# Transposes behind the gate products, two PSUM banks for the out products and one for the variance, keys split inside the state-space loop, and the last attention sums inverted in place

## The edit

All parts are independent of each other in the code. In `state_space`:

- the transposes stand behind the gate product in PE's step, and `xt` behind `sg` in DVE's;
- `b_out` is two banks, tile i in bank i % 2; the variance has a bank of its own; a tile waits for the add of the tile before the last;
- `xs` has three buffers in place of four;
- keys are split in pieces of 128 rows x 256 columns, two a round, in steps 2 and 4: SP loads a piece (issued in steps 0 and 3), ACT makes hi, POOL lo, SP stores both one step later. After 16 rounds all 16 tiles are done, so the block's tail and all of `cross_attention` split no keys any more.

In `cross_attention` the last tile skips both DRAM trips: DVE inverts the sums where ACT put them, in two halves of 256 columns, POOL multiplies and adds each half, SP stores each half.

```diff
@@ state_space
-        xs = sb("xs", [P, 4, CHUNK], F32)
+        xs = sb("xs", [P, XS, CHUNK], F32)
+        kpart = sb("kpart", [P, 2, E // 2], F32)
...
-        b_gate, b_turn, b_y, b_out = ps("b_gate"), ps("b_turn"), ps("b_y"), ps("b_out")
+        b_gate, b_turn, b_y, b_out = ps("b_gate"), ps("b_turn"), ps("b_y"), [ps("b_out0"), ps("b_out1")]
-        b_var = b_hs[1][:, 0:NT]
+        b_var = ps("b_var")[:, 0:NT]
-        def out_bank(s, tail):
-            return {3: b_gate, 4: b_turn}.get(s, b_out) if tail else b_out
+        def out_bank(s, i, tail):
+            return {4: b_gate, 5: b_turn}[s] if tail and s > 3 else b_out[i % 2]
...
 sync, in step:
+                    if s - 1 in KEYS:
+                        u, at = key_part(g, s - 1)
+                        sp.wait_ge(klo_ok, u + 1)
+                        for part in range(2):
+                            sp.dma_start(sh.d_k[part][at], kpart[:, 1 - part, :]).then_inc(k_st, 16)
+                    if s in (0, 3):
+                        u, at = key_part(g, KEYS[s // 3])
+                        after(sp, k_st, 32 * u)
+                        sp.dma_start(kpart[:, 0, :], sh.d_ctx[at]).then_inc(k_ld, 16)
...
 tensor:
                     pe.wait_ge(sum_ok, HPG * (u + 1))
-                    pe.wait_ge(conv_ok, 3 * k)
+                    after(pe, vare_ok, u)
...
-                    after(pe, acc_ok, NT * u + i - (min(s - 2, 2) if tail and s > 2 else 0))
+                        after(pe, acc_ok, NT * u + i - 1)
...
-                        if stats(g, s - 1, first) is not None:
-                            pe.wait_ge(vare_ok, stats(g, s - 1, first) + 1)
...
 scalar, in step (the wait for tanh's buffer, and the key piece):
-                        if known(first, s, 4):
-                            act.wait_ge(skip_ok, k - 3)
+                        if known(first, s, XS):
+                            act.wait_ge(skip_ok, k - XS + 1)
...
+                        if s in KEYS:
+                            u, _ = key_part(g, s)
+                            act.wait_ge(k_ld, 16 * (u + 1))
+                            act.activation(kpart[:, 1, :].bitcast(F32R), kpart[:, 0, :], ACT.Copy).then_inc(khi_ok, 1)
...
 gpsimd, at the end of step:
+                    if not tail and s in KEYS:
+                        u, _ = key_part(g, s)
+                        pool.wait_ge(khi_ok, u + 1)
+                        a = kpart[:, 0, :]
+                        pool.tensor_tensor(a.bitcast(F32R), a, kpart[:, 1, :], ALU.subtract).then_inc(klo_ok, 1)
@@ cross_attention (key rows, key parts and their waits leave every engine's program)
...
-                straight(step, NS, ROUNDS, 4)
+                straight(step, NS, ROUNDS, 3)
+                p = LAST % 2
+                pool.wait_ge(pv_rd, LAST + 1)
+                pool.wait_ge(o_st[p], 16 * (LAST // 2))
+                for i in range(2):
+                    c = slice(i * E // 2, (i + 1) * E // 2)
+                    pool.wait_ge(recip_ok, LAST + i + 1)
+                    pool.tensor_tensor(o[:, p, c], pv[:, p, c], rsum[:, p, c], ALU.mult).then_inc(scaled_ok, 1)
+                    pool.wait_ge(scaled_ok, LAST + i + 1)
+                    pool.tensor_tensor(o[:, p, c], o[:, p, c], sh.acc[:, LAST - HT, c], ALU.add).then_inc(o_ok, 1)
...
-                straight(step, NS, ROUNDS, 3)
+                straight(step, NS, ROUNDS, 2)
+                p = LAST % 2
+                dve.wait_ge(sum_rd, LAST + 1)
+                dve.wait_ge(scaled_ok, LAST - 1)
+                for i in range(2):
+                    c = slice(i * E // 2, (i + 1) * E // 2)
+                    dve.reciprocal(rsum[:, p, c], ssum[:, p, c]).then_inc(recip_ok, 1)
```

176 lines of the change are left out of this document (84 added, 92 removed).

## What the kernel has to compute

```python
def state_space(x):                      # 8 sequences of 256, 32 heads of 128, B and C in 8 groups
    gate, hbc, dt = split(x @ in_proj_w.T)
    hs, B, C = split(silu(causal_conv(hbc) + conv_b))
    dt = softplus(dt + dt_bias)
    y = Y_diag(C, B, decay, hs * dt) + Y_off(...) + D * hs
    h = y * silu(gate)
    h = h * rsqrt(mean(h * h over groups of 512) + 1e-6)
    return norm_w * h @ out_proj_w.T
def cross_attention(q, ctx):             # 8 heads of 32 rows; q = layernorm(x), k = v = ctx
    sm = softmax(einsum('bdm,bdn->bmn', q, ctx) / sqrt(32))
    return einsum('bmn,bcn->bcm', sm, ctx)
x = x + state_space(layernorm(x)); x = x + cross_attention(layernorm(x), ctx); x = x + experts(layernorm(x))
```

## Where the time went without the edit

| quantity | value |
|---|---|
| median of 3 runs | 2174.16 us (2173.77 to 2178.09) |
| profiled execution, its own time | 2172.05 us |
| span of its instructions | 2170.3 us |
| PE busy | 2029.4 us, 94% |
| DVE / ACT / POOL busy | 68% / 58% / 41% |
| state_space block | 322.7 to 1664.4 us |
| cross_attention block | 1664.4 to 1998.4 us |
| mean granted TensorE clock | 0.971 |

### Profiler output for the unedited kernel

How to read it: one execution, slowest core, us unless ns; L and a number is a source line. 1 busy time by engine, 2 the same in 40 slices (tenths; PEclk the granted TensorE clock), 3 DMA queues, 4 the chain that set the end, 5 groups by cost and what they waited for, 6 DMA issues and landing times. The chain is left out here.

```text
span 2170.3 us, 28737 instructions
## 1 busy us (share of the span) xinstructions
PE 2029.4 (94%) x9864; PEld 1545.8 (71%) x9864; DVE 1465.9 (68%) x2205; ACT 1258.8 (58%) x2499; POOL 886.8 (41%) x691
## 2 busy tenths in 40 slices
PE   5898978999999999999999999999996899995898
PEld 4676867888888888888888888888884333331677
DVE  5787866777766776777776776777674777761653
ACT  3455547566666665665665765765661577774432
POOL 1233333453553543543553543644543123321542
PEclk9999999999999999999999999999998799998899
DMA  4142224131232221235421223221214768853433
GB/s 159 51 151 76 85 96 150 54 83 55 58 101 88 60 77 56 63 127 160 122 73 44 74 81 91 81 66 46 84 44 119 207 188 226 221 158 93 147 94 101
DMA packets 197839, 222.97 MB, mean 103 GB/s; under 512 B 17984, under 2 KB 124608, under 8 KB 197440
## 3 DMA queue, kind: packets, MB, share of 16 engines
q1 hardware_dynamic: 197264, 220.36, 34.5%
q10 hardware_dynamic: 432, 0.79, 0.2%
HBM read 176.53 MB, written 44.56 MB: 102 GB/s over the span
## 5 line engine op out<-in xcount | busy, mean ns | idle before, releaser
L1114 DVE SCALAR_TENSOR_TENSOR s_cb<-b_hs,convp,s_cb 128x510 f32<-128x510 f32 (+2 forms) x384 | 286.8, 747 | 328.0 <-ACT s_cb L995 317.8
L1064 POOL TENSOR_TENSOR s_h_lo<-s_hf,s_h_hi 128x512 fp32r<-128x512 f32 x128 | 170.1, 1329 | 399.0 <-ACT s_h_hi L1004 398.8
L995 ACT ACTIVATE s_cb<-b_hs,convp 128x512 f32<-128x512 f32 x128 | 99.3, 776 | 327.0 <-PE b_hs L173 319.3
L1622 DVE TENSOR_REDUCE x_mx<-x_b_s 128x1 f32<-128x512 f32 x256 | 168.3, 685 | 86.6 <-PE x_b_s L1453 86.2
L983 ACT ACTIVATE s_lm<-s_csl,cs 128x128 f32<-128x128 f32 x512 | 199.8, 390 | 0.0
L1557 ACT ACTIVATE x_pt<-x_b_t 128x512 f32<-128x512 f32 x256 | 148.6, 597 | 75.4 <-PE x_b_t L1466 71.7
L1049 POOL TENSOR_TENSOR s_w_lo<-s_raw,s_w_hi 128x512 fp32r<-128x512 f32 x64 | 98.9, 1565 | 144.5 <-ACT s_w_hi L964 144.5
L897 PE MATMUL s_b_out<-s_o_hi,s_h_hi 128*128 128x512 f32 x504 | 149.5, 419 | 6.8 <-DVE acc L1102 6.8
L940 PE MATMUL s_b_y<-s_lm,s_xt 128*128 128x256 f32 x512 | 152.3, 379 | 0.0
L1453 PEld LDWEIGHTS x_b_s<-x_stack_k,x_stack_q 96*128 96x128 f32 x256 | 51.3, 201 | 136.2 <-DVE x_mx L1622 103.8
L1453 PE MATMUL x_b_s<-x_stack_k,x_stack_q 96*128 96x512 f32 x256 | 123.6, 491 | 24.8 <-DMA x_stack_k<-key_hi 13.8
(11 more groups left out here) (250 smaller groups left out, 5085.1 us busy)
## 6 DMA issues: line engine op xcount, KB each, us to landing
s_csl<-decay_rows SPq DMA_DIRECT2D x128, 256.0 KB, 3.7
s_raw<-in_winT SPq DMA_DIRECT2D x124, 256.0 KB, 4.2
s_raw<-in_woutT SPq DMA_DIRECT2D x64, 256.0 KB, 4.2
cbt_rows<-b_cbt SPq DMA_DIRECT2D x16, 768.0 KB, 4.1
s_cbt<-cbt_rows SPq DMA_DIRECT2D x32, 384.0 KB, 5.1
b_raw<-in_winT SPq DMA_DIRECT2D x36, 256.0 KB, 4.9
x_stack_q<-query_hi SPq DMA_DIRECT2D x32, 256.0 KB, 5.9
m_raw<-in_gu SPq DMA_DIRECT2D x32, 256.0 KB, 3.1
```

What stands on the lines that cost most here:

```text
L1064: pool.tensor_tensor(h_lo[:, s2 // HPG, s2 % HPG, :], hf[:, s2 % 2, :], h_hi[:, s2 // HPG, s2 % HPG, :].bitcast(F32), ALU.subtract).then_i ...
L1114: dve.scalar_tensor_tensor(out=o, in0=two(b_hs[s % 2][:, :])[:, :, 0:S - d], scalar=sh.convp[:, bass.ds(j, 1), CTAPS - 1 - d], in1=o, op0= ...
L1622: dve.tensor_reduce(mx[:, j, i:i + 1], b_s[m % 2][:, :], AX_X, ALU.max).then_inc(max_ok, 1)
```

## Measured

The kernel now needs 1.6% less time.

The changed kernel took 2139.4 us, median of 4 runs (2138.15 to 2139.72), against 2173.97 us before on the same chip (2170.43 to 2178.09): ratio 0.984, 95% interval 0.982 to 0.986. The profiled execution took 2139.4 us with a span of 2137.7. Run again beside other kernels it gave 2139.9 us (2136.42 to 2144.94, ratio 0.986, interval 0.984 to 0.988). The forecast was 2147 us, with a range of 2138 to 2159: the time lies 1.4 us above the lower end. The kernel gained 31 to 35 us where 26 were expected.

A forecast was written before the change was run, and what follows sets the result against it. PE was taken to bound both loops, so only its waits and block ends pay. The terms summed to -26.0 us: 2146 us from the profiled 2172.05, 2148 against the median; it said 2147, range 2138 to 2159.

The forecast's parts named there:

- What bounds it, and what the banks remove: In state_space PE is the bound; separate banks remove its waits for the variance, 7.5 us, and out tiles, 9.4 us.
- The moved transposes, -1.0: In state_space's plain steps, moving the four transposes next to y saves 0.02 us each, 2 us at most; taken as -1.
- Rival D: In state_space the seam from fp32 to fp32r is longer than start times show: another 11 us won, 2136 us; chance 0.07.
- rival A: In state_space steps, transposes cost 0.11 us more beside y, 127 times: +14 us, 2162 us; chance 0.10.
- rival B: In state_space DVE becomes late and PE waits again; half of 17 us of removed waits returns, 2156 us; chance 0.10.
- The port that VectorE and GpSimd share: In the state_space loop, POOL key pieces could hold DVE up about 0.7 us each, 22 us in all, unseen by PE.
- Keys: Key splits are hidden in state_space's rounds; removing them from cross attention gives 0.5 us, and 0.3 at its start.
- rival C: In state_space the second key piece's round trip is late for ACT: at 10 us late 2179 us, slower than before; chance 0.03.
- Start, +0.4: At state_space's start the filled xs wait wins no time, and transposes and y stand behind the next gate product: +0.4 us.
- Tail, -1.1: In state_space's block tail the final chain starts earlier by the out tile's wait: 1.1 us of its 1.2 gained.
- Last sums, -6.6: At cross attention's end, last sums without memory trips let the next block's first load go out 6.6 us sooner.
- Rival E: At cross attention's end the sums in place win little because of a slow reciprocal: 2151 us; chance 0.10.

## Review

### Why the prediction was right, and where not

**What bounds it, and what the banks remove:** right. Predicted 0.47 and 0.67 us a round; with the banks alone the 14 rounds lost 16.0 us, which is 14 x 1.14. Two more waits for `vare` stood outside these rounds (0.98) and the tail's for the bank was worth 1.4, which makes 18.4; the prediction's terms make 18.0, and the run showed 18.3. Reading from start to start, past the 0.3 and 0.4 that the list of waits gives, was what made these terms right.

**The moved transposes, -1.0: this is the step that was mis-sized.** It was put at -1.0 and measured 6 us: -6.16 in the rounds, -6 by the run with the order put back. The prediction compared 1.37 us with 1.35 up to the gate product's second third, and called the difference of 0.02 the seam. The product was two thirds short: these also run at 0.92 where 0.91 is full pace, so the whole product loses 0.05, about 5 us of the 6.16. Most of the rest is the out product's 0.02, which I had in no row and whose cause is open. Also the seam was multiplied by 112 steps, and the early tile's steps have it as well. The bounds were wrong on the good side too: up to -2, where nothing excluded more.

**Rival D** had the mechanism and about twice its size: 0.1 us a step beyond the 0.02, by the drawn duration of the first third; measured 0.05 beyond. 2139.4 lies nearer to its 2136 than to 2147. The argument against it, that ends are modelled and starts are not, was sound; but it should have sent me to the last start of the product instead of the second. The forecast's error, 7.6 us, is 5 us of this step, and 1.7 us ahead of the block that no part of the change touches; what is left is about a microsecond. That the time still fell into the range, by 1.4 us, is luck: its lower end was set to leave out rival D, half of which came true.

**Transposes beside y (rival A):** the unseen pair costs nothing: 0.43 from the first transpose to y, the low end of the bounds.

**DVE's order (rival B):** right. DVE idles 0.70 us ahead of each `xs`, 89.2 us in all, and its idle ahead of the taps fell from 328.0 to 244.1 us; PE never waits for it in the rounds. The run with the order alone shows the price without cover: there `s_vare`, which PE did wait for, came later, and the round was no shorter. I had put the 0.7 us at nothing for the consumers of the next step, and that holds only because the variance has its own bank. The prediction didn't name this tie between two parts of the change.

**The port that VectorE and GpSimd share:** a key piece did hold VectorE up, but by less than its own length. With the keys alone `xs` was busy 8.6 us more over 32 pieces, 0.27 each, where the prediction allowed 0.7 each and 22 us in all. That is the direction of the rule of the Trainium skill (SBUF — State Buffer, "SBUF: two separate sides"). In the changed kernel DVE's product of `lm` also rose, from a mean of 1079 ns to 1345, and POOL's subtraction for the weights from 1565 to 1757. This is not the keys' doing: it was 1078 with the keys alone and 1079 with the order put back, but 1335 with the order alone, which has no key pieces. With the old order `lm` took 2.04 us in place of 0.95 in 15 of 128 steps, with the new one in 45 or 46, each time beside a POOL subtraction: the new order makes `lm` later and moves it into them. As in the sum, PE saw none of it in the rounds.

**Keys (rival C):** hidden in the rounds, as predicted; ten runs, ratio 1.000. The 0.8 us that they were to give in cross attention didn't show: 0 to 0.4 at its start. In its middle, the first score product to the copy of the sums, the two profiles of the changed kernel took 309.0 and 306.8 us and before took 308.4, so it can't be told.

**Start, +0.4: too small, and hidden in the total.** The whole start took 93.80 us before and 93.85 after. Up to the block's first statistics, though, the kernels with the old order took 50.8 us (before), 51.0 (banks alone) and 50.9 (order put back), and those with the new one 53.1 and 52.0 (the changed kernel's two profiles) and 52.4 (order alone): 1.1 to 2.3 us more. 1.0 to 1.5 us in the changed kernel is a longer wait that the prediction didn't have, of the first statistics for POOL's first sum of squares: 0.81 us before and with the banks alone, 1.38 with the order alone, 1.17 with the keys alone, 1.84 and 2.34 in the changed kernel. In its first profile the rest lies ahead of the first y product, behind the stop of 6.74 us and its slow thirds: y came 20.9 us into the block, in the second profile 19.4, before 19.3. From the first statistics to the second it was 43.06 us before, at a clock of 0.96, 41.00 at 1.00 with the banks alone, and 40.78 at 1.00 and 43.94 at 0.92 in the changed kernel's two profiles. That the totals of before and after agree is chance.

**Tail, -1.1: 1.4.** The row in the table above hides this too. From the last round's second statistics to those of the tail it took 29.13 us before, 27.22 with the banks alone and with the order put back, and 27.16 after. Of these 1.9 us 0.49 is a wait for `vare`, and 1.4 the tail's wait for the bank. What follows differs by the clock and not by the edits. PE's windows from the last statistics on (length, PE busy, granted clock), before and with the banks alone:

```profile
1647.53:1661.23 13.70, 13.70 (x56) 0.88 0.31 114
```
```profile
1626.57:1640.27 13.70, 12.08 (x56) 1.00 0.42 154
```

The same 56 matmuls took 1.6 us less where the clock did not fall. The changed kernel was at 13.69 and 0.88, the kernel with the gate product held back, which has the same tail, at 12.08 and 1.00.

**Last sums, -6.6:** 6.3 to 6.4 in the profiles with the edit, 5.7 by the run. The reciprocal took 1.68 us a half, so the first half was 0.94 us late for POOL; but POOL was free 0.5 us sooner behind the copy than read, and the last store landed in 2.9 us and not 3.3. That the gain came out near 6.6 is partly luck. My estimate from the 0.25 us row was 1.4; that from the Trainium skill (VectorE: DVE Perf Modes, "Walkthrough: the 8-slice pipeline in each mode"), 2.1 with a gain of 5.2. The row lies between, and the gain nearer to mine: POOL waited 0.94 us for the first half and none for the second, since its multiply and add of the first half covered it. **Rival E** falls.

### What to carry to other kernels

Measure a seam to the end of the product behind it, and with a pair of kernels if the product's thirds differ by 0.01 us: 0.05 us a step, 127 times, was nearly a fifth of this change. Keep plain float32 work in one piece among float32r products. And before parts of a change are priced one by one, look for the wait that ties them: the same reordering made the rounds 1 us longer with one bank and 6 us shorter with two, because it moved both what had filled a wait and the instruction that ended another. And where an instruction gets slower, look at which of the parts brings it: here the longer `lm` looked like the keys' and came with the order.

### What the runs showed of the hardware

- A float32r product of 12 matmuls of 512 columns takes 2.72 us behind float32r work and about 0.05 more behind plain float32 (thirds 1.01, 0.92, 0.92 behind transposes that give up 0.07 of their 0.43 to it). Changing inside the product three times costs 0.07.
- Plain float32 work beside plain float32 work has no seam: four transposes take 0.43 us ahead of more transposes and ahead of y.
- A reciprocal of 128 x 256 takes 1.68 us from SBUF and from PSUM alike, 6.6 ns a column, where a plain pass of 512 columns takes 0.68.
- One stop of 6.74 us, and also one of 2.27, was followed by products at thirds of 1.7 to 1.9 us, the lower clock, and the same products behind stops of 2.54 and 1.18 us by thirds of 0.91 to 1.03. So it isn't the length of the last stop alone that decides; what else does was not tried. The same program had 40 us of loop at a clock of 1.00 in one execution and 0.92 in another, 3.2 us apart.
- A GpSimd subtraction of 128 x 256 (0.73 us) beside a VectorE product of 128 x 512 with both inputs in SBUF lengthens the latter by 0.27 us on average, from 0.70.
